# Two-part fp16 gathers with one power-of-two scale a layer, and a keeping sweep that also adds the rests of renewed chunks, with one plain sweep fewer

## What was changed

The gathers use two fp16 parts of rows that are first multiplied with a power of two, one for each layer. It is found from the squares of all rows of the layer (`square_rows`, `row_sizes`, `power_of_two`); VectorE lays down whole scaled rows (`whole_rows`), and ScalarE (`first_parts`) and VectorE (`second_parts`) make the parts. The scale is taken out again behind the gathers. The `h0` products of layer 2 get banks of their own (`own_rows`), two tiles ahead. One plain sweep is left out. In the keeping sweep the units of chunks 1 to 3 also add the products with the rests of the chunks already renewed in that sweep: the first products go through banks 0 to 3 into z, the second through banks 4 to 7. Three limits that decide about a way back or more counts are changed as well.

```diff
-        row_part = [region(ROWS_AT + n * T * D // 2, T * D // 2, R).bitcast(BF16)
-                    .rearrange("p (t d) -> p t d", t=T) for n in range(3)]
-        left = [region(LEFT_AT + n * D, D, R) for n in range(2)]
+        adj_flat = region(A_AT, T * N + 2, R).bitcast(F16)
+
-        SWEEPS = [Sweep(None, (), FIRST), in_place, in_place, in_place, in_place, in_place,
+        SWEEPS = [Sweep(None, (), FIRST), in_place, in_place, in_place, in_place,
                   Sweep(FIRST, (0, 1), SECOND, frozen=True, keep=True, less=True),
                   Sweep(SECOND, (0,), SECOND, less=True),
                   Sweep(SECOND, (0,), SECOND, less=True),
                   Sweep(SECOND, (0,), None, frozen=True, less=True)]
-        KEEP = 6
+        KEEP = 5
...
-            for n in range(2 * T):
-                pool.wait_ge(part2_ready, n + 1)
-                nc.gpsimd.tensor_tensor(row_part[2][:, n % T, :], left[n % 2], row_part[1][:, n % T, :],
-                                        ALU.subtract).then_inc(part3_ready, 1)
...
+            def row_sizes(layer):
+                wait_bank(pe, "size", layer)
+                pe.wait_ge(row_squared, (layer + 1) * T)
+                fill(nc.tensor.matmul(bank("size", layer)[:, 0:T], ones_f[0:R, :], row_sq[0:R, layer, :],
+                                      start=True, stop=True), "size", layer)
...
-                    pe.wait_ge(part3_ready, s + 1)
                     for m in range(parts):
+                        if m == 0:
+                            pe.wait_ge(part1_ready, s + 1)
+                        elif m == counted_:
+                            pe.wait_ge(part2_ready, s + 1)
                         for n, (a, w) in enumerate(NBLK):
                             nc.tensor.matmul(bank("agg1", f * B + n)[:, 0:w],
-                                             row_part[m // counted_][:, s, f * P:(f + 1) * P],
+                                             row_parts[:, s, m // counted_, f * P:(f + 1) * P],
                                              adj[m % counted_][:, s, a:a + w], start=(s == 0 and m == 0), stop=False)
...
+            def own_rows(t):
+                wait_bank(pe, "own2", t)
                 pe.wait_ge(folded22, K)
                 for k in range(K):
                     at = k * N + t * R
-                    mm = nc.tensor.matmul(bank("agg2", t), h0_flat[:, at:at + P], w22[:, k, :],
-                                          start=False, stop=(k == K - 1))
-                fill(mm, "agg2", t)
+                    mm = nc.tensor.matmul(bank("own2", t), h0_flat[:, at:at + P], w22[:, k, :],
+                                          start=(k == 0), stop=(k == K - 1))
+                fill(mm, "own2", t)
...
-                    gather_columns(3, f, 1)
+                    gather_columns(2, f, 1)
             pe.wait_ge(folded12, K)
             for t in range(T):
                 pe.wait_ge(res1_ready, (K - 1) * B + ((t + 1) * R - 1) // BANK + 1)
                 through("y2", t, colA, w12)
+            row_sizes(1)
+            for t in range(AHEAD):
+                own_rows(t)
...
             with pe.Else():
                 for t in range(T):
-                    gather_rows(3, t, 1)
+                    gather_rows(2, t, 1)
+                    if t + AHEAD < T:
+                        own_rows(t + AHEAD)
                     if t > 0:
                         turn_late(t - 1)
-            for stage, t in LAST_STAGES[2 * T - 1:]:
...
+            def first_products(i):
+
+                n = KEEP * U + i
+                j, a, w = span_of(i)
+                half = 4 * (n % 2) if i < Q else 0
+                if i <= Q:
+                    pe.wait_ge(z_added, n + 1 - U)
+                else:
+                    pe.wait_ge(first_kept, i - Q)
+                if is_laid(n - 2):
+                    pe.wait_ge(unit_gated, 2 * n - 3)
+                for late in range(2):
+                    pe.wait_ge(oper_ready, min(KEEP * U, KEEP * U + i + 1 - Q * (2 - late)))
+                    for q in range(4):
+                        for part in range(2):
+                            for k in range(K - 1, K) if late else range(K - 1):
+                                mm = nc.tensor.matmul(ps[:, half + q, 0:w], w_part[part][:, k, q, j * P:(j + 1) * P],
+                                                      oper[FIRST][:, k, a:a + w], start=(part == 0 and k == 0),
+                                                      stop=(part == 1 and k == K - 1))
+                mm.then_inc(unit_summed if i < Q else first_summed, 1)
+
+            def second_products(i):
+
+                n = KEEP * U + i
+                j, a, w = span_of(i)
+                pe.wait_ge(z_added, n + 2 - U)
+                pe.wait_ge(oper_ready, n + 1 - Q)
+                for q in range(4):
+                    for k in range(j):
+                        mm = nc.tensor.matmul(ps[:, 4 + q, 0:w], w_part[0][:, k, q, j * P:(j + 1) * P],
+                                              oper[SECOND][:, k, a:a + w], start=(k == 0), stop=(k == j - 1))
+                mm.then_inc(unit_summed, 1)
+
             def unit(n, s, sw, i, _):
 
                 if not sw.parts:
+                    return
+                if sw.keep:
+                    if i < Q:
+                        first_products(i)
+                    if Q - 1 <= i < U - 1:
+                        first_products(i + 1)
+                    if i >= Q:
+                        second_products(i)
...
-            def first_part(stage, t, n):
-
+            def square_rows(stage, layer, t):
+
+                n = layer * T + t
                 wait_filled(act, stage, t)
-                nc.scalar.activation(row_part[0][:, t, :], bank(stage, t)[0:R, :], ACT.Copy,
-                                     scale=norm_c[0:R, t:t + 1]).then_inc(part1_ready, 1)
-
-            def second_part(stage, t):
-
-                wait_emptied(act, stage, t)
-                nc.scalar.copy(row_part[1][:, t, :], left[t % 2]).then_inc(part2_ready, 1)
-
-            def row_parts(stage):
+                if n >= 2:
+                    act.wait_ge(row_squared, n - 1)
+                nc.scalar.activation(squared_row[t % 2], bank(stage, t)[0:R, :], ACT.Square, scale=norm_c[0:R, t:t + 1],
+                                     accum_out=row_sq[0:R, layer, t:t + 1]).then_inc(row_squared, 1)
+
+            def first_parts(stage, layer):
+                act.wait_ge(scale_known, layer + 1)
                 for t in range(T):
-                    first_part(stage, t, t)
-                    if t > 0:
-                        second_part(stage, t - 1)
-                second_part(stage, T - 1)
+                    wait_emptied(act, stage, t)
+                    if t >= T // 2:
+                        act.wait_ge(part2_ready, layer * T + t - T // 2 + 1)
+                    nc.scalar.activation(row_parts[:, t, 0, :], whole_row[:, t, :], ACT.Copy,
+                                         scale=up[0:R, layer:layer + 1]).then_inc(part1_ready, 1)
...
-            def left_out(stage, n_before):
+            def whole_rows(stage, layer):
 
                 for t in range(T):
-                    n = n_before + t
-                    dve.wait_ge(part1_ready, n + 1)
-
-                    if n >= 2:
-                        dve.wait_ge(part3_ready, n - 1)
-                    empty(nc.vector.scalar_tensor_tensor(out=left[t % 2], in0=bank(stage, t)[0:R, :],
-                                                         scalar=norm_c[0:R, t:t + 1], in1=row_part[0][:, t, :],
-                                                         op0=ALU.mult, op1=ALU.subtract), stage, t)
+                    dve.wait_ge(row_squared, layer * T + t + 1)
+                    empty(nc.vector.tensor_scalar(whole_row[:, t, :], bank(stage, t)[0:R, :], norm_c[0:R, t:t + 1], None,
+                                                  ALU.mult), stage, t)
+
+            def power_of_two(layer):
+
+                at = slice(layer, layer + 1)
+                wait_filled(dve, "size", layer)
+                empty(nc.vector.tensor_reduce(rows_sq[:, at], bank("size", layer)[:, 0:T], AX.X, ALU.add), "size", layer)
+                wait_emptied(dve, "size", layer)
+                nc.vector.tensor_scalar(half_exp[:, at], rows_sq[:, at].bitcast(I32), 24, None, ALU.arith_shift_right)\
+                    .then_inc(scale_step, 1)
+                dve.wait_ge(scale_step, 2 * layer + 1)
+                nc.vector.tensor_scalar(up[:, at].bitcast(I32), half_exp[:, at], -(1 << 23), 204 << 23, ALU.mult, ALU.add)\
+                    .then_inc(scale_known, 1)
+                nc.vector.tensor_scalar(down[:, at].bitcast(I32), half_exp[:, at], 1 << 23, 50 << 23, ALU.mult, ALU.add)\
+                    .then_inc(scale_step, 1)
+
+            def second_parts(layer, span):
+                for t in span:
+                    dve.wait_ge(part1_ready, layer * T + t + 1)
```

(151 more changed lines are left out.)

## What the kernel has to compute

```python
def gcn2_layer(h, h0, norm, w1, w2, b, beta):       # twice: layer 1 on h0 itself, layer 2 on its result
    x = h * norm
    agg = segment_sum(x[src], dst) * norm           # 20000 edges, 1250 nodes, 512 columns
    f, f0 = agg * 0.9, h0 * 0.1
    return relu((1 - beta) * f + beta * (f @ w1) + (1 - beta) * f0 + beta * (f0 @ w2) + b)

def lstm(x):                                        # one row after the other, 1250 steps, 512 hidden
    c = sigmoid(W_f[x_t, h]) * c + sigmoid(W_i[x_t, h]) * tanh(W_c[x_t, h])
    h = sigmoid(W_o[x_t, h]) * tanh(c)

h = layernorm(x) @ fc_w.T + fc_b                    # 1250 x 512, fp32
norm = max(in_degree, 1) ** -0.5
x = x + gcn2_layer(gcn2_layer(h, h, ...), h, ...)
x = x + lstm(layernorm(x))
```

## Baseline

| what | before |
|---|---|
| median of three runs | 919.13 us (918.55 to 923.01) |
| the profiled execution, its own time | 919.6 us |
| span of its trace | 917.7 us |
| TensorE busy | 870.9 us (95%) |
| VectorE busy | 559.1 us (61%) |
| ScalarE busy | 484.7 us (53%) |
| GpSimd busy | 296.3 us (32%) |
| mean granted clock of TensorE | 0.991 |
| share of the chain that ended last: TensorE, VectorE, ScalarE | 86%, 6%, 3% |

### One profiled run, no edit

The page is one execution under the profiler, slowest core; times in us unless marked ns, Lnnn a source line. Parts: engine busy times, 40 slices in busy tenths (PEclk is TensorE's granted clock), DMA queues, the critical chain, the costliest instruction groups (busy, mean ns, idle before and its releaser), DMA issues.

```text
span 917.7 us, 14169 instructions
## 1 busy us (share of the span) xinstructions
PE 870.9 (95%) x4502; PEld 504.7 (55%) x4502; DVE 559.1 (61%) x1030; ACT 484.7 (53%) x974; POOL 296.3 (32%) x462
## 2 busy tenths in 40 slices
PE   3799899999999999999999999999999999999993
PEld 1344534455544444445455466666666777566672
DVE  5976874740011233232333269999999566999986
ACT  7633534200013100004655469999999454888793
POOL 3422303100003100000221136666666333566662
PEclk9999999999999999999999999999999999999997
DMA  9000001000000601001111049000000000000003
GB/s 287 16 1 1 0 1 58 2 1 1 1 0 1 195 25 32 23 23 34 46 46 47 11 196 360 5 1 1 1 2 1 1 2 1 1 2 1 1 1 113
DMA packets 18737, 35.42 MB, mean 39 GB/s; under 512 B 1427, under 2 KB 9807, under 8 KB 18290
## 3 DMA queue, kind: packets, MB, share of 16 engines
q1 hardware_dynamic: 18671, 34.55, 11.5%
HBM read 19.18 MB, written 15.36 MB: 38 GB/s over the span
## 4 chain that ended last, share of the span: by engine, by line
PE 86%; DVE 6%; ACT 3%; issue 2%; POOL 1%; DMA 0%; SPq 0%; DVEq 0%; POOLq 0%
PE ps L864 33%; PE ps L832 15%; PE ps L651 8%; PE ps L784 7%; PE ps L765 7%; PE ps L666 4%; PE ps L789 4%; PE ps L702 4%; PE ps L772 4%; DVE arena L1349 2%; DVE arena L1199 1%; DVE arena L1198 1%; ACT arena L936 1%; ACT arena L1068 1%; ACT arena L929 1%
## 5 line engine op out<-in xcount | busy, mean ns | idle before, releaser
L864 PE MATMUL ps<-arena 128*128 128x313 f16 (+1 forms) x2560 | 350.5, 296 | 2.6 <-ACT ps L1088 1.8
L864 PEld LDWEIGHTS ps<-arena 128*128 128x128 f16 x2560 | 240.0, 97 | 113.1 <-ACT ps L1088 19.7
L604 POOL TENSOR_TENSOR arena<-arena 128x313 f32<-128x313 f32 (+1 forms) x160 | 121.2, 758 | 349.4 <-ACT arena L1070 255.0
L1068 ACT ACTIVATE arena<-arena 128x939 f32<-128x939 f32 (+1 forms) x160 | 157.6, 985 | 69.7 <-DVE arena L1349 52.9
L1349 DVE SCALAR_TENSOR_TENSOR arena<-ps,arena 128x936 f32<-128x936 f32 (+3 forms) x144 | 169.4, 1176 | 30.7 <-PE ps L864 30.6
L1363 DVE TENSOR_TENSOR_SCAN arena<-arena 128x313 f32<-128x313 f32 (+1 forms) x160 | 166.7, 1042 | 7.2 <-POOL arena L604 7.1
L832 PE MATMUL ps<-arena 128*128 128x512 f32 (+1 forms) x384 | 134.6, 512 | 0.0
L832 PEld LDWEIGHTS ps<-arena 128*128 128x128 f32 x384 | 72.3, 189 | 61.3 <-issue 61.1
L1198 DVE TENSOR_SCALAR arena<-arena 125x500 bf16<-125x500 int16 x208 | 71.8, 345 | 26.5 <-PE ps L702 24.2
L1092 ACT ACTIVATE arena<-arena 128x313 f32<-128x313 f32 (+1 forms) x160 | 73.6, 460 | 9.6 <-DVE arena L1363 4.4
L624 POOL TENSOR_TENSOR arena<-arena 128x313 f16<-128x313 f32 (+1 forms) x96 | 71.0, 740 | 8.9 <-DVE arena L1312 8.7
(11 more groups left out here) (164 smaller groups left out, 808.6 us busy)
## 6 DMA issues: line engine op xcount, KB each, us to landing
zx_kept<-arena SPq DMA_DIRECT2D x1, 10000.0 KB, 27.0
arena<-in_L_gnn_w SPq DMA_DIRECT2D x4, 1024.0 KB, 12.1
arena<-in_x SPq DMA_DIRECT2D x5, 448.0 KB
x_kept<-arena SPq DMA_DIRECT2D x10, 224.0 KB
arena<-x_kept SPq DMA_DIRECT2D x1, 2240.0 KB
out<-arena SPq DMA_DIRECT2D x10, 224.0 KB
arena<-in_L_ffn_W_f SPq DMA_DIRECT2D x8, 256.0 KB, 2.9
arena<-in_L_ffn_W_i SPq DMA_DIRECT2D x8, 256.0 KB, 3.1
```

The source lines that it names most:

```text
L604: nc.gpsimd.tensor_tensor(g[:, 1, :], g[:, 1, :], g[:, 3, :], ALU.mult).then_inc(ig_ready, 1)
L864: mm = nc.tensor.matmul(ps[:, 4 * (n % 2) + q, 0:w], w_part[part][:, k, q, j * P:(j + 1) * P], oper[sw.source][:, k, a:a + w], start=(part ...
L1068: nc.scalar.activation(g[:, 0:3, :], z[:, 0:3, :], ACT.Sigmoid).then_inc(unit_gated, 1)
```

## Expected

TensorE, busy for 95% of the span and holding 86% of the chain of waits, was taken as the bound. First gather, second gather and sweeps: 919.1 - 15 - 20 - 10.5 = 873.6, taken as 874 us; 866 to 883 in 8 of 10 cases.

## On the chip

Run time went down by 5.0%.

The change makes the kernel faster: 874.31 us (872.8 to 875.08) where the kernel before takes 919.66 us beside it; the ratio is 0.9499, 95% interval 0.947 to 0.9528. The profiled execution took 873.65 us, with a span of 871.9 us; TensorE is busy for 815.1 us of it (870.9 before). First come the pieces of the chain of waits of the kernel after that answer to the earlier trace rows (start in us, us, what): the first gather and y2, then the second gather and z, then the keeping sweep.

What follows compares the result with a forecast made beforehand.

Steps and rivals of the forecast that it cites:

- First gather: Layer 1's gather: passes with two parts of three save 21.3 us, a start 6.3 us later takes some back; net -15 us.
- Second gather: Layer 2's gather: twenty products a tile for thirty save 21.6 us over ten tiles, about 1.5 us stays open; net -20 us.
- The plain sweep left out: Sweeps: five plain sweeps take 176.1 us, so leaving one out gives 35.2 us.
- The keeping sweep: Sweep with 96 added products (12.8 us) and gaps behind VectorE's additions into z: 69 us becomes about 93 us, +24.5.
- the signals: Keeping sweep from its fifth unit: about 0.25 us of waiting besides VectorE's 1.47 us addition into z.
- The way to slower: Three sweeps behind the keeping sweep: gaps lower TensorE's clock, 102 us more, near 976 us; slower by over 0.5%: chance 0.03.

## Review

### Why the prediction was right

**The main cause is TensorE's work that went away, on a stretch where nothing else ends later.** The kernel was bound by TensorE (95% busy). The products of the two gathers take 42.9 us less, and after the new waits the stages up to the end of the second gather are 34.4 us shorter in the trace; the kernel with the gathers' change alone measured 886.1 us against 918.7. The sweeps give the other 11.4 us in the trace: a plain sweep of 33.7 us went away, and the keeping sweep and what is behind it took 22.3 us of that back. With the sweeps' change alone the kernel took 908.4 us against 918.7. The forecast was 874 us, the measured time 874.3.

**First gather: forecast -15 us, measured -14.3.** A pass with 60 products in place of 90 took 10.65 us in place of 15.97, as forecast from the number of products. The forecast start was 174.8 us, 6.3 later than before, because VectorE makes five of the second fp16 parts before it empties the degree banks that the gather needs; it started at 173.96. When VectorE emptied those banks first, the wait of TensorE before the gather fell from 6.33 to 2.89 us. What was missed is small: after the wait TensorE's granted clock stood at 0.50, so the first pass took 12.26 us and not 10.65. These 1.6 us took back the 0.8 us of the earlier start, and 0.8 more.

**Second gather: forecast -20 us, measured -20.1.** Twenty products took 4.32 us in place of 6.48 for thirty. The h0 products, moved to banks of their own and two tiles ahead, hid the making of the parts: TensorE stood for 1.0 us before the product that sums the squares of y2's rows, took 0.36 us for it and ran on from there. The forecast had 1.5 us for the two.

**The plain sweep left out: forecast -35.2 us, measured -33.7 in the trace and -33.2 when it alone was left out.** This term was over-sized by 1.5 us. It was a fifth of a window of 176.1 us, which reached 3.9 us into the keeping sweep: the five took 172.3 us (VectorE's additions first cover four gates at 715.42 us, and the first unit of the keeping sweep takes 4.3 us before that). That is half of the error. The other half is in the division: four plain sweeps took 138.6 us and five 172.3, so one more costs 33.7 us where a fifth of 172.3 is 34.5.

**The keeping sweep: forecast 93 us, measured 92.3.** The forecast said that from the fifth unit on the first products (frozen states by both parts of the weights) wait until VectorE has added four gates into z, since banks 0 to 3 are theirs alone, and that the second products (with the rests of renewed chunks) run inside that gap. The period is 5.97 to 6.03 us in all three chunks: about 4.44 of products, 1.47 of VectorE and 0.06 of signals. With half of the second products left out the period did not move and the kernel took 873.2 us. With one gate of four added, and every product kept, the units fell to 5.0, 5.3 and 5.9 us by chunk and the kernel to 866.9 us. So the gap is set by the addition and not by the number of products. Two terms were off and nearly cancel: the signals take 0.06 us where 0.25 were put down, and the products behind a gap take 4.44 us where the steady ones take 4.25. The 69 us for the sweep before, again a window, was 0.8 us too much: it took 68.2.

**The end: not forecast, -1.8 us between the two traces.** From the last addition of the keeping sweep to the end the kernel before took 138.4 us and the kernel after 136.6. The other traces say that part of this is scatter: with the old sweeps it took 138.1 (gathers' change alone) and 137.6 us (one plain sweep less), with the new ones 137.1 (sweeps' change alone). So the change brings about 1 us here. What of it does so stays open: the squares of the rests are taken in eight halves in place of four whole rows, and the keeping sweep ends with lighter units, but neither was tried by itself. This term and the over-sized plain sweep nearly cancel. So the waits and the paths that the forecast named held, and two of its terms were mis-sized or left out; that its sum came within 1 us of the measured time is in part luck: the forecast gives 45.5 us in all and the spans differ by 45.8, with errors of up to 1.8 us and of both signs in between. (The two terms of the sweeps, -35.2 and +24.5, make -10.7; -10.5 was put into the sum.)

**The way to slower**, a clock that the gaps of the keeping sweep lower for the sweeps behind it, did not come: the granted clock was 1.00 in every window from 643 to 812 us, with a gap of 1.5 us in each 6 us up to 735, and 0.93 in the last 59 us, where the kernel before had 0.92. A little of it came in the kernel with half of the second products: behind a wait of 2.39 us at the end of its keeping sweep the clock fell to 0.50, and the next 41 products took 7.28 us in place of 5.66. The wait of 6.33 us ahead of the first gather brought 0.50 as well. The Trainium skill, TensorE: Matmul & The Clock Gate, section "HAM oscillation — how this bites in real kernels", has a kernel whose clock falls in each of its waits for data of several microseconds; the trace agrees for the wait of 6.33 us.

### What to carry to other kernels

Where one engine is busy for 95% of the span, price a change stage by stage by the durations of its own products (with borders taken from an operation that changes its shape there, not from a round number), and then look only for new waits of that engine: here a bank emptied late left TensorE idle for 6.3 us, and banks that no longer take turns for most of some 11 (the 92.3 us of the keeping sweep less 608 products at 0.133), and both could be read from the order of VectorE's work. Giving half of the banks to one kind of product turned each evacuation of that half into a gap, 1.5 us for four gates here; work that may run in the other half was free up to the length of the gap.

### What the runs showed of the hardware

A wait of TensorE in a stretch that was otherwise full cost more than its length: 6.33 us of waiting, and 1.6 us in the products behind it. These are windows of 2 us of the kernel after around the wait ahead of the first gather (the second figure behind TensorE's busy time is its count; PEclk is the third number from the end):

```profile
166.00:168.00 2.00, 1.63 (x7) 0.95 (x5) 1.05 (x3) 0.22 (x2) 0.00 (x0) 1.00 0.04 8
...
170.00:172.00 2.00, 0.00 (x0) 0.00 (x0) 2.00 (x4) 2.00 (x5) 0.00 (x0) 0.52 0.03 8
...
174.00:176.00 2.00, 2.00 (x6) 0.83 (x7) 2.00 (x4) 2.00 (x5) 0.00 (x0) 0.50 0.03 8
...
178.00:180.00 2.00, 2.00 (x13) 1.14 (x12) 2.00 (x3) 0.00 (x0) 0.00 (x0) 1.00 0.00 0
```

The clock fell to 0.50, the level of 1.2 GHz, while TensorE stood, and six products ran in the 2 us where thirteen ran later at 1.00. The kernel with the gathers' change alone shows the same (0.50, and 12.28 us for the pass). With the degree banks emptied first the wait was 2.89 us, and the clock was 0.57 between 172 and 176 us all the same. In the kernel with half of the second products the keeping sweep ends with a wait of 2.39 us, and the clock fell behind that too (a row of its timeline with the wait, then a window):

```profile
737.19 0.78 PE L898 MATMUL ps<-arena 128*128 128x312 f16 x4 [2.39 <-DVE arena L1465]
...
738.00:740.00 2.00, 2.00 (x9) 1.20 (x8) 2.00 (x3) 1.52 (x5) 1.42 (x2) 0.50 0.00 0
```

The gaps of 1.5 us in the keeping sweep left it at 1.00, in this kernel and in the kernel after.
